# Two layers of attention and gated feed-forward over 16 rows: the row stages' timetables and PSUM seats drawn anew

## What was changed

All tables of TIMES (SyncE, GpSimd, TensorE, ScalarE, VectorE) that order the row stages get new times, and SEATS a new bank for nearly every product. No instruction, wait, semaphore or buffer is added or taken away; the length of a stage in the tables (178.7555) and the tables of the opening stay. Points at slots that emit nothing are dropped. The parts of the diff that are spoken of here:

```diff
         "sync": {
             "b": ((1.3, 2.3),
-                  (-0.06161, 0.93839)),
+                  (-115.86315, -114.86315)),
             "head": ((0, 9.5, 12, 17, 29.6),
-                     (-13.57442, -10.67782, 21.78004, 34.99895, 45.90457)),
+                  (-119.68794, -111.71562, -105.31605, -82.1704, -60.28517)),
...
         "tensor": {
-            "b": ((1, 2, 2.2, 2.4, 2.6, 3, 3.2, 3.4, 5, 7, 7.4, 8.4, 8.8, 9, 9.4, 9.8, 10.4, 10.8, 11, 11.4,
-                   11.8, 12.4, 12.8, 13, 13.4, 13.6, 13.8, 14.4, 14.6, 14.8, 15, 15.4, 15.8, 16.4, 16.8, 17.4,
-                   17.8, 18.4, 18.8, 19.8, 23, 24),
-                  (-6.80248, -5.01001, -4.4498, -4.4478, -4.12794, -3.59676, -3.5589, -2.89492, 8.31566,
-                   18.96148, 20.9465, 25.54489, 27.8425, 27.8445, 30.07742, 30.2481, 31.72389, 31.77687,
-                   31.77887, 35.15366, 37.37326, 37.37526, 39.4095, 39.69439, 40.22709, 43.7027, 44.04315,
-                   44.23308, 45.08893, 45.15807, 46.1778, 48.73676, 50.44994, 53.13496, 54.5883, 55.38311,
-                   55.79623, 56.23461, 59.75569, 59.93899, 65.94653, 67.18784)),
-            "head": ((4.5, 6, 16, 16.7, 17.4, 18.1, 18.8, 19.5, 20.2, 20.9, 21.6, 22.3, 23, 23.7, 24.4, 25.1,
-                      25.8, 26.5, 29),
-                     (4.73043, 7.79548, 44.56747, 44.56947, 51.93823, 51.94023, 53.11957, 53.12157, 53.12357,
-                      55.73465, 55.88804, 58.49846, 60.13867, 60.56714, 60.84324, 61.10759, 62.12938, 62.65557,
-                      63.82111)),
...
+            "b": ((1, 2, 2.2, 2.4, 2.6, 3, 3.2, 3.4, 5, 7, 7.4, 8.4, 8.8, 9, 9.4, 9.8, 10.4, 10.8, 11, 11.4, 11.8, 12.4, 12.8, 13, 13.4, 13.6, 13.8, 14.4, 14.6, 14.8,
+                   15, 15.4, 15.8, 16.4, 16.8, 17.4, 17.8, 18.4, 18.8, 19.8, 23, 24),
+                  (-4.70011, -3.73595, -3.73594, -3.73593, -3.60339, -3.60338, -2.10084, -2.10083, 11.04912, 21.32386, 22.21061, 25.05569, 26.49722, 26.49723, 29.2154,
+                   29.21541, 32.45129, 33.93982, 33.93983, 35.10249, 35.82696, 35.95793, 38.10513, 38.83013, 39.08154, 39.64012, 39.64013, 39.64014, 41.0412, 41.4475,
+                   42.10583, 42.47689, 43.26084, 45.30676, 52.48797, 54.11203, 56.34567, 57.91919, 59.95835, 59.95836, 68.74861, 70.2826)),
+            "head": ((4.5, 6, 16, 16.7, 17.4, 18.1, 18.8, 19.5, 20.2, 20.9, 21.6, 22.3, 23, 23.7, 24.4, 25.1, 25.8, 26.5, 29),
+                  (8.56149, 11.00374, 41.8997, 42.01334, 45.08408, 45.26005, 49.22768, 49.60151, 52.47198, 53.25575, 53.80226, 55.43187, 56.47114, 57.52966, 59.05644,
+                   59.54226, 62.01872, 62.17236, 65.92316)),
...
         "vector": {
...
-            "b": ((0, 0.2, 0.5, 1.5, 2.6, 3, 3.2, 3.5, 5.1, 5.2, 5.3, 5.35, 7.1, 7.2, 7.3, 7.35, 9.1, 9.2, 9.3,
-                   9.35, 9.95, 11.1, 11.2, 11.3, 11.35, 11.95, 13.1, 13.2, 13.3, 13.35, 13.95, 14.7, 15.1,
...
-                  (-12.57035, -12.26776, -6.65453, -4.35884, -3.13277, 0.82104, 1.09433, 10.27277, 11.60748,
-                   13.08831, 14.4535, 14.99046, 20.54034, 23.63675, 26.50997, 27.32916, 30.71909, 30.77052,
-                   30.77252, 31.14248, 31.14448, 33.77838, 33.7976, 36.11884, 36.3991, 40.15812, 41.631,
...
-            "head": ((1, 1.2, 1.5, 6.2, 6.5, 6.6, 6.7, 6.8, 16, 16.7, 17.4, 18.1, 18.8, 19.5, 20.2, 20.9, 21.6,
...
-                     (-6.32339, -0.40776, 1.67281, 10.33674, 12.04096, 13.46987, 24.95384, 30.55816, 45.57243,
...
+            "b": ((0, 0.2, 0.5, 1.5, 2.6, 3, 3.2, 3.5, 5.1, 5.2, 5.3, 5.35, 7.1, 7.2, 7.3, 7.35, 9.1, 9.2, 9.3, 9.35, 9.95, 11.1, 11.2, 11.3, 11.35, 11.95, 13.1, 13.2,
...
+                  (-12.16387, -9.25872, -4.81172, -3.19859, -0.13645, 3.69295, 5.34672, 5.34673, 10.66487, 12.62752, 13.98802, 15.88466, 26.33197, 27.22717, 29.46932,
+                   30.04819, 30.8847, 33.05921, 33.05922, 33.05923, 36.03771, 40.96558, 40.99145, 40.99146, 41.94747, 45.44111, 46.83982, 47.26852, 47.39578, 47.39579,
...
+            "head": ((1, 1.2, 1.5, 6.2, 6.5, 6.6, 6.7, 6.8, 16, 16.7, 17.4, 18.1, 18.8, 19.5, 20.2, 20.9, 21.6, 22.3, 23, 23.7, 24.4, 25.1, 25.8, 26.5, 28),
+                  (-3.70428, -0.60232, 4.3994, 10.13784, 10.13785, 19.31244, 36.51522, 37.8672, 48.0503, 49.35224, 53.00312, 53.86815, 53.86816, 53.86817, 53.86818,
...
 SEATS = {
...
-    "b": "550243503111500034533453305032530452",
-    "head": "32010321541515105430",
...
+    "b": "143215403313055204255215340531121202",
+    "head": "23204214205350453012",
...
-    "feed": "433230540"}
+    "feed": "133021540"}
```

More of the change, by code:

```diff
@@ L251 @@
             "b": ((1.3, 2.3),
-                  (-0.06161, 0.93839)),
+                  (-115.86315, -114.86315)),
             "head": ((0, 9.5, 12, 17, 29.6),
-                     (-13.57442, -10.67782, 21.78004, 34.99895, 45.90457)),
+                  (-119.68794, -111.71562, -105.31605, -82.1704, -60.28517)),
             "f": ((0, 8.1, 14.2),
-                  (-129.22774, -124.54517, -67.15646)),
-            "a": ((14, 34, 36, 56, 59, 83),
-                  (-137.1201, -124.26509, -119.78701, -106.34444, -91.74503, -67.28961)),
+                  (-224.29872, -218.62507, -135.00454)),
@@ L259 @@
+            "a": ((34, 36, 56, 59, 83),
+                  (-234.76596, -233.75305, -215.11404, -212.45223, -142.23001)),
             "finish": ((14.7, 15.7),
-                       (-67.57821, -66.57821))},
+                  (-122.28279, -121.28279))},
         "gpsimd": {
             "gate": ((0, 1),
-                     (-53.54468, -52.54468)),
+                  (-27.46077, -26.46077)),
             "b": ((0.5, 1.5),
-                  (-44.93433, -43.93433)),
+                  (-26.44749, -25.44749)),
@@ L266 @@
             "head": ((1, 2),
[1 row of a table removed]
+                  (-18.34706, -17.34706)),
             "f": ((5, 6.5, 10.4, 11.9, 15.8, 17.3, 21.2, 22.7, 47, 70, 71.5, 75.4, 76.9, 80.8, 82.3, 86.2, 87.7),
[2 rows of a table removed]
+                  (-150.04429, -132.58509, -110.26134, -110.26133, -93.27491, -90.42809, -57.75941, -35.62484, -34.00526, -24.02217, -21.19812, -15.057, -15.05699,
+                   10.34845, 10.34846, 10.34847, 10.34848)),
             "feed": ((6.8, 7.8),
-                     (-110.06641, -109.06641))},
+                  (-163.53796, -162.53796))},
@@ L273 @@
         "tensor": {
[8 rows of a table removed]
-            "head": ((4.5, 6, 16, 16.7, 17.4, 18.1, 18.8, 19.5, 20.2, 20.9, 21.6, 22.3, 23, 23.7, 24.4, 25.1,
[54 rows of a table removed]
[5 rows of a table added]
+            "head": ((4.5, 6, 16, 16.7, 17.4, 18.1, 18.8, 19.5, 20.2, 20.9, 21.6, 22.3, 23, 23.7, 24.4, 25.1, 25.8, 26.5, 29),
[31 rows of a table added]
             "feed": ((6.05, 6.425, 8.05, 8.55, 8.65, 9.05, 9.15, 9.55, 9.65, 9.7, 10.2, 10.7),
-                     (-118.53227, -114.11254, -101.92485, -98.84182, -97.89662, -97.52407, -97.52207,
-                      -97.52007, -97.47651, -95.86399, -86.35619, -86.17209))},
+                  (-119.5603, -114.95133, -104.52507, -102.37397, -102.05544, -102.05543, -102.05542, -101.64841, -101.02144, -101.02143, -98.27594, -85.94631))},
@@ L340 @@
         "scalar": {
             "gate": ((112, 113),
[7 rows of a table removed]
-            "head": ((4.6, 6.1, 29.05),
[38 rows of a table removed]
+                  (-15.15867, -14.15867)),
+            "b": ((1, 2, 2.1, 2.2, 2.3, 2.4, 3, 3.2, 3.4, 6, 7, 7.4, 8, 8.4, 9, 9.4, 10, 10.4, 11, 11.4, 12, 12.4, 13, 13.4, 13.6, 14, 14.4, 15, 15.4, 16, 16.4, 17,
+                   17.4, 18.4, 23, 24),
+                  (-9.81152, -6.90364, -6.90363, -3.9505, -3.54532, -3.53154, -3.19052, -2.70267, -2.02226, 16.07646, 19.15392, 19.77072, 26.50625, 28.43368, 32.04651,
+                   32.04652, 33.72166, 35.74663, 38.00963, 39.65569, 39.6557, 45.13218, 46.18397, 46.21643, 47.02, 51.00016, 51.94901, 51.94902, 51.94903, 54.31642,
+                   56.32284, 57.74825, 58.51917, 60.26589, 68.20849, 69.98987)),
@@ L388 @@
+            "head": ((4.6, 6.1, 29.05),
[24 rows of a table added]
             "feed": ((6.175, 8.3, 8.55, 9.05, 9.55),
-                     (-116.73057, -106.30141, -103.55657, -103.17137, -100.22011)),
+                  (-117.51624, -104.83553, -102.7212, -102.69226, -101.8368)),
             "finish": ((11.2, 12.2),
-                       (-63.94697, -62.94697))},
+                  (-66.73689, -65.73689))},
         "vector": {
             "gate": ((113, 113.2, 113.4),
[9 rows of a table removed]
-            "head": ((1, 1.2, 1.5, 6.2, 6.5, 6.6, 6.7, 6.8, 16, 16.7, 17.4, 18.1, 18.8, 19.5, 20.2, 20.9, 21.6,
[31 rows of a table removed]
[6 rows of a table added]
@@ L435 @@
+            "head": ((1, 1.2, 1.5, 6.2, 6.5, 6.6, 6.7, 6.8, 16, 16.7, 17.4, 18.1, 18.8, 19.5, 20.2, 20.9, 21.6, 22.3, 23, 23.7, 24.4, 25.1, 25.8, 26.5, 28),
[17 rows of a table added]
             "feed": ((6.55, 6.8, 7.1, 8.8, 9.3, 9.8, 10.725),
```

(18 more changed lines are left out.)

## The program it belongs to

```python
x = L0_attn_x                                   # (16, 512, 128)
xn = _layernorm(x, axis=-1)
s = _L0_attn_ref(xn, ...)                       # 16 heads of 8, full softmax over 512 keys
g = _silu(_L0_ffn_ref(xn, ...))                 # 8 experts of 512, the one with the largest logit
x = x + s * g
xn = _layernorm(x, axis=-1)
s = _L1_attn_ref(xn, ...)                       # window of 32 and 64 pooled latents, gated
g = _silu(_L1_ffn_ref(xn, ...))                 # two layers: qkv, rotary, window of 64, gated feed-forward
x = x + s * g
```

## Where the time went without the edit

| | before |
|---|---|
| time, median of 3 (lowest, highest) | 3321.49 us (3308.93, 3323.37) |
| the profiled execution | 3324.53 us, span 3322.7 us |
| TensorE matmul busy | 3023.1 us (91%) |
| VectorE busy | 2424.8 us (73%) |
| ScalarE busy | 2329.6 us (70%) |
| GpSimd busy | 1226.8 us (37%) |
| granted TensorE clock, mean | 0.96 |
| chain that ended last, by engine | PE 54%, DVE 19%, ACT 9%, issue 4% |

### Profiler output for the unedited kernel

How to read it: one execution, slowest core, us unless ns; L and a number is a source line. 1 busy time by engine, 2 the same in 40 slices (tenths; PEclk the granted TensorE clock), 3 DMA queues, 4 the chain that set the end, 5 groups by cost and what they waited for, 6 DMA issues and landing times.

```text
span 3322.7 us, 84797 instructions
## 1 busy us (share of the span) xinstructions
PE 3023.1 (91%) x34588; PEld 1880.2 (57%) x34588; DVE 2424.8 (73%) x4986; ACT 2329.6 (70%) x4768; POOL 1226.8 (37%) x778
## 2 busy tenths in 40 slices
PE   5899698989999999999999999999999999999876
PEld 5279446555565656565555656565655556565644
DVE  6722577868787878778687878787787878787743
ACT  4453387877777777878777776778787777777744
POOL 1133043443333333444433332434444333333433
PEclk9699699999999999999999999999999999999988
DMA  5446101101010111110010101111100101011000
GB/s 141 116 139 184 39 28 35 26 27 27 24 43 24 36 29 35 32 35 26 19 36 23 43 24 36 29 35 32 35 26 22 32 24 43 24 36 28 9 10 4
DMA packets 128575, 134.10 MB, mean 40 GB/s; under 512 B 18100, under 2 KB 111070, under 8 KB 128190
## 3 DMA queue, kind: packets, MB, share of 16 engines
q1 hardware_dynamic: 123648, 119.37, 12.9%
q0 software_dynamic: 4544, 9.32, 1.3%
HBM read 81.06 MB, written 30.28 MB: 34 GB/s over the span
## 4 chain that ended last, share of the span: by engine, by line
PE 54%; DVE 19%; ACT 9%; issue 4%; POOL 2%; DMA 1%; SPq 1%; POOLq 0%; ACTq 0%; DVEq 0%
PE bank L1482 6%; PE bank L2066 6%; PE bank L1496 4%; PE bank L724 4%; PE bank L1466 4%; PE bank L2110 3%; PE bank L2052 3%; DVE turn_f L2239 3%; PE bank L2042 3%; PE bank L2033 2%; PE bank L1768 2%; PE bank L2005 2%; ACT area L2128 2%; DVE nmax_a L1612 2%; DVE ss L2232 2%
## 5 line engine op out<-in xcount | busy, mean ns | idle before, releaser
L1553 ACT ACTIVATE prob_a<-bank 128x512 f32<-128x512 f32 x1024 | 560.7, 603 | 127.4 <-PE bank L1496 122.1
L1612 DVE TENSOR_REDUCE nmax_a<-bank 128x1 f32<-128x512 f32 x768 | 497.1, 683 | 71.0 <-PE bank L1466 68.7
L1972 POOL TENSOR_TENSOR rn<-ss,minus_half 128x16 f32<-128x16 f32 x128 | 396.3, 3096 | 278.6 <-DVE ss L2234 275.4
L1995 POOL TENSOR_TENSOR rs_f<-rs_f,minus_half 128x4 f32<-128x4 f32 x32 | 33.0, 1032 | 1041.7 <-DVE rs_f L1347 1041.7
L1978 POOL TENSOR_TENSOR turn_f<-turn_f 128x512 f32<-128x512 f32 x256 | 325.2, 1291 | 196.4 <-DVE turn_f L2239 196.3
L2128 ACT ACTIVATE area<-bank 128x512 f32<-128x512 f32 x640 | 353.1, 605 | 58.7 <-PE bank L2066 48.5
L1496 PE MATMUL bank<-Qst_a,Kst_a 74*128 74x512 bf16 x1024 | 375.2, 389 | 13.8 <-DVE nmax_a L1612 6.5
L1466 PE MATMUL bank<-Kst_a,Qst_a 72*128 72x512 bf16 x768 | 301.7, 393 | 15.5 <-ACT prob_a L1553 6.4
L2239 DVE TENSOR_TENSOR turn_f<-area,rotf 128x1024 f32<-128x1024 f32 x256 | 303.4, 1216 | 7.8 <-POOL area L1982 6.8
L1482 PE MATMUL bank<-prob_a,V_a 128*18 128x512 f32 x2048 | 275.7, 611 | 19.1 <-ACT prob_a L1553 17.8
L1982 POOL TENSOR_TENSOR area<-turn_f,rn 128x1024 f32<-128x1024 f32 x128 | 243.9, 1905 | 18.4
(11 more groups left out here) (304 smaller groups left out, 6819.6 us busy)
## 6 DMA issues: line engine op xcount, KB each, us to landing
Qst_a<-dq_a SPq DMA_DIRECT2D x192, 96.0 KB
Kst_a<-dk_a SPq DMA_DIRECT2D x192, 96.0 KB
area<-in_W SPq DMA_DIRECT2D x25, 512.0 KB, 4.6
dq_a<-prob_a SPq DMA_DIRECT2D x80, 128.0 KB
V_f<-in_W SPq DMA_DIRECT2D x14, 512.0 KB, 4.5
dk_a<-prob_a SPq DMA_DIRECT2D x48, 128.0 KB
ys_d<-otok_f SPq DMA_DIRECT2D x39, 128.0 KB, 3.6
x_a<-in_x_in SPq DMA_DIRECT2D x16, 256.0 KB, 2.8
```

The source lines that it names most:

```text
L1553: nc.scalar.activation(dst, bk.full(act, product)[rows, :], func, **kw).then_inc(a_emptied["act"], 1)
L1612: nc.vector.tensor_reduce(out=nmax_a[:, g, t, j:j + 1], in_=bk.full(dve, f)[:], op=ALU.max, axis=AX.X, negate=True).then_inc(emptied, 1)
L1972: nc.gpsimd.tensor_tensor(rn[:, t % 2], ss[:, t % 2], minus_half[:], ALU.pow).then_inc(f_root, 1)
```

## Expected

TensorE was taken to bound the row stages, idle about 142 us from 540 to 2940 us; closing about a fifth, 28 us, gave 3321 - 28 = 3293. Prediction: 3295 us, range 3245 to 3350.

## Timing with the edit

Run time went down by 0.69%.

| | before | after |
|---|---|---|
| time, median (lowest, highest), 11 runs each | 3321.49 us (3308.93, 3328.09) | 3297.13 us (3287.59, 3313.48) |
| ratio | | 0.9931, 95% interval 0.9912 to 0.9951 |
| the profiled execution | 3324.53 us | 3290.88 us |
| granted TensorE clock of the profiled execution | 0.960 | 0.966 |

The kernel became 24.4 us (0.7%) faster; 3295 us was forecast and 3297.13 us measured.

What follows compares the result with a forecast made beforehand.

Steps and rivals of the forecast that it cites:

- 2 us in each of 14 row stages: Full row stages: the new order closes about a fifth of TensorE's idle time, 28 us in all, giving 3293 us.
- TensorE bounds the row stages: Ordinary row-stage stretch: TensorE busy 150.55 of 160 us, VectorE 125.96, ScalarE 119.92; only TensorE's 9.45 us idle can move.
- short gaps all over the stage close: TensorE's waits in row stages, largest 0.5 to 1.3 us each: reordering puts another ready product ahead, new seats remove bank waits.
- The way to a slower kernel: Row stages: TensorE waits uncovered for the later stack, 2.5 us in 14 stages, 35 us, about 3356 us; slower chance 0.26.

## Review

### Why the prediction came out right in its time and wrong in its reason

**The time and the direction were right.** 3295 us was forecast, from 2 us in each of 14 row stages, 28 us. The median fell by 24.4 us, from 3321.49 to 3297.13 us, ratio 0.9931 (0.9912 to 0.9951). The number is luck: the 2 us were a fifth of TensorE's idle time by guess, and the gain did not come out of that idle time.

**The step that failed: TensorE bounds the row stages, all busy times stay, only TensorE's idle time can move, and short gaps all over the stage close.** In the profiled executions TensorE's idle time per row stage went from 10.39 to 10.78 us. What fell was its busy time, 172.36 to 170.06 us, mostly because it spent 1.95 instead of 5.36 us of a stage at half clock. And the gain is not all over: cut at TensorE's products, nine of twelve parts of a stage sum to 121.00 us before and 121.05 after. A busy share over 160 us hid that one stretch of the stage has another limit. In the 22.6 us between the second and the fourth score tile of the two-layer branch's second layer, VectorE was busy 21.25 us and TensorE 18.43: there the end is set by VectorE's order, and TensorE's gaps are waits for VectorE's subtractions.

**The main cause of the gain is the later place, in VectorE's order, of the last two steps of the split** (the cutting of the next row's keys and queries into three bf16 parts). Before, they stood in that stretch ahead of a maximum and a subtraction that TensorE waited for; after, they stand behind them. In stages of both kernels at full clock the stretch fell from 22.59 to 21.05 us, over 14 stages from 23.18 to 21.30 us in the mean: 26 us, about the whole gain. The run that shows it: the kernel after with only these two steps put back early took 3330.68 us, 33.6 us more than after's 3297.13, ratio 1.0038 (1.0017 to 1.006) to the kernel before. There the subtraction began 2.24 us later and the stretch took 2.24 us more, 23.29 us. So without this place nothing of the gain is left.

**Two things make the place count, the order and GpSimd.** The split's last step takes 1.23 us after, and took 1.76 to 2.93 us before, when GpSimd worked beside it. With the two steps alone moved in the old order the stretch lost 2.42 us at full clock, of which 1.70 are this step's shortening. With them put back in the new order VectorE's busy time in the stretch rose by only 0.38 of the 2.24 us; there it was nearly all order. How the 1.5 us of the change itself divide was not measured.

**It is necessary, and not enough.** The old order with only these two steps moved back took 3389.83 us (ratio 1.0214, 1.0186 to 1.0243): the stretch fell to 20.17 us, but the next row's first score products then waited for the stack (the split's parts, written to DRAM and read back), 41.2 us in 13 stages, and the part behind grew from 37.16 to 43.46 us. With these score products moved back as well, the wait was gone and the time that of before (ratio 1.001, 0.9988 to 1.0033): two new waits of 0.8 and 0.5 us a stage took what the stretch had given. So the place is worth 1.1% inside the new order and, with these products moved too, nothing inside the old one. The rest of the new order, with its seats, is what keeps the gain; with the new times on the old seats the kernel took 3483.51 us. Which of its many other moves do that was not taken apart further, and stays open.

**The way to a slower kernel was a true mechanism with a wrong condition.** The forecast feared that the split moves back by about 5 us and the first score product by two places only, so that TensorE waits 2 to 3 us a stage for the stack, for 3356 us. In the old order it did wait, by 3.2 us a stage, and the kernel took 3389.83 us, more than was feared because the clock also fell to half behind the wait. In the change this wait is 3.7 us in all stages together: measured from the fourth score tile, the split's end moved back by 3.5 us and the first score product by 2.8 us (medians of 14 stages), so the stack had nearly the time that it had before. The forecast saw the split only as something that others wait for, and not as work that stands in front of what others wait for: it priced the cost of the move and overlooked its gain.

**The clock is not the main cause, though it looked so.** From 540 to 2940 us, 11 of the 16 falls to 1.2 GHz in before stood right behind one 1.23-us wait of TensorE, in after 2 of 7. But with that wait filled with idle products the kernel before had 58 us less at half clock (75.1 to 17.1) and gained 6 us, ratio 0.9981 (0.9962 to 1.0); TensorE then waited 14.9 us longer for VectorE's subtractions, two waits of 6.3 and 1.9 us having become 13.9 and 9.2. And the kernel after with this wait in one piece took 3296.98 us, with 81.9 us of half clock in its profiled execution. Put at one granted clock by lines through their runs, after is still 16 to 23 us faster than before.

### What to carry to other kernels

Ask of each stretch of a stage which engine sets its end, by cutting the stage at products and reading there the busy time of every engine and the waits between them; a share over the whole stage hides a short stretch with another limit. In this kernel, idle time or half clock on the engine that does not set the end of a stretch was nearly free, and filling it moved the wait by a few products. Judge the move of an instruction by both sides, what waits for it and what it stands in front of, and expect to move its consumers, and their buffers, with it.

### What was not expected of the hardware

A VectorE subtraction with two SBUF inputs (128x1024, f32 to bf16) takes 1.23 us when GpSimd is idle, and longer while GpSimd's add or multiply runs: in all 14 row stages of before it ended 1.08 to 1.09 us after GpSimd's multiply had ended, wherever in the multiply it began, and so took 1.76 to 2.93 us. GpSimd's timeline of before, beside one such subtraction:

```profile
922.98 1.90 POOL L1982 TENSOR_TENSOR area<-turn_f,rn 128x1024 f32<-128x1024 f32 x1
```

The subtraction that began at 923.04 ended at 925.97, which is 1.09 us after this multiply ended (922.98 + 1.90 = 924.88). In the run with the split put back early it began at 1666.10, during an add (a row of two adds):

```profile
1663.73 2.88 POOL L1919 TENSOR_TENSOR turn_f<-turn_f 128x512 f32<-128x512 f32 x2 [1.94 <-DVE turn_f L2180]
1666.76 2.70 POOL L1923 TENSOR_TENSOR area<-turn_f,rn 128x1024 f32<-128x1024 f32 x1
```

It ended at 1667.70, again 1.09 us after the add (1663.73 + 2.88 = 1666.61); and the multiply that began meanwhile took 2.70 instead of 1.90 us, so GpSimd was held in turn. The Trainium skill, page "SBUF — State Buffer", section "SBUF: two separate sides", says that the port pair which the two engines share is an exclusive lock: whichever of the two instructions starts first has it to its end, and a VectorE instruction with two SBUF inputs needs it against a GpSimd instruction that reads SBUF. These traces agree for the add and the multiply. Beside GpSimd's power step of 128x16, though, a VectorE multiply with two SBUF inputs kept its 1.21 us, so not every GpSimd instruction holds VectorE up noticeably:

```profile
904.68 3.35 POOL L1972 TENSOR_TENSOR rn<-ss,minus_half 128x16 f32<-128x16 f32 x1
905.45 1.21 DVE L2239 TENSOR_TENSOR turn_f<-area,rotf 128x1024 f32<-128x1024 f32 x1
```

A wait of TensorE of 1.23 us, with two short ones ahead of it (0.28 and 0.25 us), stood ahead of 11 of the 16 falls to half clock from 540 to 2940 us; cut in two by products between (0.65 and 1.13 us), ahead of 2 of 7; made one of 1.8 us again, ahead of 10 of 19. The cost of half clock depended on the place: 20 to 26 us for 0.01 of the run's mean clock from one run of a kernel to the next, but 6 us for 0.007 where most of the falls lay in the stretch whose end VectorE's order sets.
